# Full-width convolution products, an unswapped sine product with a cast on ScalarE, and an interleaved mixing stage

## The edit

In the convolution, x gets three chunks of zeros ahead of it, written by VectorE, and each of the four products of a head takes 128 columns, with zeros where it took fewer before. In the rotary tables the sine table is stored unswapped (and the norm weights with it), so VectorE makes the sine product in one instruction, and GpSimd adds its halves crosswise in two. The cast of the weights to their high part goes from VectorE to ScalarE. In the mixing stage, each of TensorE's two mixing products of a pair is followed by the gate and up products of a tile of the next pair, the last product of a pair moves behind the next pair's transposes, the transposed choice goes to another PSUM tensor, and the order on VectorE and GpSimd follows.

```diff
-        for j, (lo, hi) in enumerate(((cos, cos), (neg, sin), (cos, cos), (neg, sin))):
+        for j, (lo, hi) in enumerate(((cos, cos), (sin, neg), (cos, cos), (sin, neg))):
...
-    xr = sb("xr", [P, KC, NS, NB])
+    xr = sb("xr", [P, 2 * KC - 1, NS, NB])
...
+            dve.memset(xr[:, 0:KC - 1], 0.0).then_inc(lead_made, 1)
...
+            pe.wait_ge(lead_made, 1)
...
-                    last = pe.matmul(yps[:, s % BANKS, d * NB:KC * NB].rearrange("p (c b) -> p c b", b=NB),
+                    last = pe.matmul(yps[:, s % BANKS, 0:KC * NB].rearrange("p (c b) -> p c b", b=NB),
                                      toep[:, s, d * P:(d + 1) * P],
-                                     xr[:, 0:KC - d, bass.ds(i * RING + s, 1), :].rearrange("p c o b -> p c (o b)"),
-                                     start=(d == 0), stop=(d == KC - 1))
+                                     xr[:, KC - 1 - d:2 * KC - 1 - d, bass.ds(i * RING + s, 1), :]
+                                     .rearrange("p c o b -> p c (o b)"), start=(d == 0), stop=(d == KC - 1))
...
# mix_phase, TensorE: the order of a pair before
-                for s in S2: (gate and up of this pair) .then_inc(proj0_done, 1)
-                for s in S2: (wait zm_ready) transpose to ps
-                for s in S2: (wait zmT_kept) low-rank product into pb
-                for s in S2: (wait x1_ready) mixing product
-                for s in S2: (wait y1d_kept, y1T_kept, y1l_kept) rank products, then W products
# and after
+            def body(it, first, last):
+                for s in S2:
+                    pe.wait_ge(zm_ready, it * 2 + s + 1)
+                    if not first:
+                        pe.wait_ge(y1h_kept, it * 2 + s - 1)
+                    pe.transpose(pt[0:E0 * R0, s, 0:P], zm[:, s, :], k.c("ident")).then_inc(zmT_done, 1)
+                if not first:
+                    hidden(it - 1, 1, False)
+                for s in S2:
+                    pe.wait_ge(zmT_kept, it * 2 + s + 1)
+                    pe.matmul(pb[:, s, :], zmT[:, s, :], lb0[:], start=False, stop=True).then_inc(base0_done, 1)
+                for s in S2:
+                    mixed(it, s, first)
+                    if not last:
+                        gate_and_up(it + 1, s, 1 if first else 2)
+                ranks(it, 0, first, last)
+                hidden(it, 0, first)
+                ranks(it, 1, first, last)
...
# mix_phase, VectorE after: x1 of both tiles, keep(it-1, 1), then for each tile copies(it, s) and gates(it+1, s), then keep(it, 0)
...
# project_phase, ScalarE
+            def cast(g, c):
+                act.wait_ge(wraw_in[c], g * 16 + 16)
+                if c == 0 and (not isinstance(g, int) or g >= 2):
+                    act.wait_ge(proj_done, (g - 1) * TILES)
+                act.copy(wh[:, bass.ds(g % 2, 1), c, :].rearrange("p o n -> p (o n)"), wraw[:, c, :]).then_inc(whigh, 1)
...
+                    if t < KC and more:
+                        cast(j + 2, t)
...
# project_phase, VectorE
-                dve.tensor_copy(high, wraw[:, c, :]).then_inc(whigh, 1)
                 dve.wait_ge(whigh, g * KC + c + 1)
...
-                    for o in range(2):
-                        last = dve.tensor_tensor(dst2[:, :, o], src2[:, :, 1 - o],
-                                                 bc(sinw[:, t, o * HD // 2:(o + 1) * HD // 2], 1, HH), ALU.mult)
-                    last.then_inc(parts_ready, 1)
+                    dve.tensor_tensor(qs[:, t % 2, :].rearrange("p (g d) -> p g d", d=HD), src, bc(sinw[:, t], 1, HH), ALU.mult)\
+                        .then_inc(parts_ready, 1)
...
# project_phase, GpSimd
-                    pool.tensor_tensor(qc[:, t % 4, :], qc[:, t % 4, :], qs[:, t % 2, :], ALU.add).then_inc(sum_ready, 1)
+                    for o in range(2):
+                        last = pool.tensor_tensor(cos_part[:, :, o], cos_part[:, :, o], sin_part[:, :, 1 - o], ALU.add)
+                    last.then_inc(sum_ready, 1)
```

More of the change, by code:

```diff
@@ L291, in s4_phase @@
     toep_in = [k.sem(f"toep_in{s}") for s in range(RING // 2)]
-    conv_done, conv_kept, early_in = k.sem("conv_done"), k.sem("conv_kept"), k.sem("early_in")
+    conv_done, conv_kept, early_in, lead_made = (k.sem(n) for n in ("conv_done", "conv_kept", "early_in", "lead_made"))
     rotary = Rotary(k, sb)
@@ L306, in _ @@
             rotary.load(sp)
-            sp.dma_start(xr[:], dram["x_rev"]).then_inc(u_in, 16)
+            sp.dma_start(xr[:, KC - 1:], dram["x_rev"]).then_inc(u_in, 16)
             for src, dst in k.early.items():
@@ L474, in peeled, with ends_peeled @@
         body(i, False)
+def ends_peeled(eng, n, body):
+    body(0, True, False)
+    with eng.Fori(1, n - 1) as i:
+        body(i, False, False)
+    return body(n - 1, False, True)
 def mix_phase(k):
@@ L535, in _, with pieces @@
             pool.wait_ge(ys_ready, 2)
[L536 to L541, removed]
-                    for s in S2:
[L543 to L548, removed]
+            def pieces(it, s):
+                at = it * 2 + s + 1
+                tile = k.y0T[:, :, bass.ds((it * 2 + s) * P, P)]
+                pool.wait_ge(proj0_done, at - 2)
+                pool.tensor_copy(ysh[:, s], tile).then_inc(ysh_ready, 1)
+                lone_wait(pool, ysh_ready, at, passed)
+                pool.tensor_tensor(ysl[:, s], tile, ysh[:, s].bitcast(F32), ALU.subtract).then_inc(ys_ready, 1)
+            def body(it, first, last):
+                if not last:
+                    for s in S2:
+                        pieces(it + 1, s)
+                if first:
+                    for c in range(KC):
+                        pool.wait_ge(w1h_ready, c + 1)
+                        pool.tensor_tensor(w1l[:, c, :], w1t[:, c, :], w1h[:, c, :].bitcast(F32), ALU.subtract)\
+                            .then_inc(w1l_ready, 1)
                 for s in S2:
@@ L556, in body, with gate_and_up @@
                     pool.tensor_tensor(x1b[:, s], x1[:, s], b1[:], ALU.add).then_inc(x1b_ready, 1)
-            peeled(pool, TILES // 2, body)
+            ends_peeled(pool, TILES // 2, body)
         @block.tensor
         def _(pe):
[L561 to L574, removed]
+            def gate_and_up(it, s, round):
+                at = it * 2 + s + 1
+                pe.wait_ge(ys_ready, at)
+                if round >= 1:
+                    pe.wait_ge(x1_ready, at - 2)
+                if round >= 2:
+                    pe.wait_ge(hx_kept, at - 4)
+                for c in range(KC):
+                    for n, (y, w) in enumerate(((ysh, gzh), (ysh, gzl), (ysl, gzh))):
+                        pe.matmul(ps[:, s, 0:NGZ], y[:, s, c, :], w[:, c, :], start=(c == 0 and n == 0),
+                                  stop=(c == KC - 1 and n == 2))
+                for c in range(KC):
+                    for n, (y, w) in enumerate(((ysh, wuph), (ysh, wupl), (ysl, wuph))):
+                        last = pe.matmul(pb[:, s, :], y[:, s, c, :], w[:, c, :], start=(c == 0 and n == 0), stop=False)
+                last.then_inc(proj0_done, 1)
@@ new lines, in mixed @@
+            def mixed(it, s, first):
+                if first:
+                    pe.wait_ge(bd_ready, 1)
+                pe.wait_ge(x1_ready, it * 2 + s + 1)
+                mixer = bd[:].rearrange("p t b d -> p (t b d)")[:, bass.ds((it * 2 + s) * P, P)]
+                for c in range(KC):
+                    last = pe.matmul(pt[:, s, c * P:(c + 1) * P], x1[:, s, c * P:(c + 1) * P], mixer,
+                                     start=True, stop=True)
+                last.then_inc(y1T_done, 1)
@@ new lines, in ranks @@
+            def ranks(it, s, first, last):
+                at = it * 2 + s + 1
+                if first:
+                    pe.wait_ge(w1_in, 80)
+                if not last:
+                    pe.wait_ge(zm_ready, at + 2)
+                pe.wait_ge(y1d_kept, at)
+                for c in range(KC):
+                    pe.matmul(ps[:, s, 192:192 + NH1], y1d[:, s, c, :], a1h[:, c, :], start=(c == 0), stop=(c == KC - 1))
+                pe.wait_ge(y1T_kept, at)
+                for c in range(KC):
+                    pe.matmul(ps[:, s, 256:256 + R1], y1T[:, s, c, :], a1w[:, c, :], start=(c == 0), stop=(c == KC - 1))
@@ new lines, in hidden @@
+            def hidden(it, s, first):
+                if first:
+                    pe.wait_ge(w1l_ready, KC)
+                pe.wait_ge(y1l_kept, it * 2 + s + 1)
+                for c in range(KC):
+                    for n, (y, w) in enumerate(((y1h, w1h), (y1h, w1l), (y1l, w1h))):
+                        last = pe.matmul(ph[:, s, :], y[:, s, c, :], w[:, c, :], start=(c == 0 and n == 0),
+                                         stop=(c == KC - 1 and n == 2))
+                last.then_inc(h_done, 1)
@@ L575, in body @@
+            def body(it, first, last):
                 for s in S2:
                     pe.wait_ge(zm_ready, it * 2 + s + 1)
```

(97 more changed lines are left out.)

## What the kernel has to compute

```python
# layer 0: a convolution along 512 positions of each sequence, for 32 heads, then a one-of-four expert layer
y = irfft(rfft(u, n=2 * L) * rfft(K, n=2 * L))[..., :L] + u * D[:, None]     # L = 512
y = y * mask
logits = y @ gate_w.T + expert_bias;  one_hot = argmax(logits)
x = x + y @ W_up.T + (lora_B . (lora_A . y) of the chosen expert)            # gate, up, low rank
# layer 1: 32 x 32 mixing matrix per sequence, then a product with W and low-rank parts
y1 = einsum('bct,bcd->bdt', x, weights[condition])
H = y1 @ W.T + b;  z = y1 @ A;  ...
# layer 3: rotary q and k
q = rmsnorm(x @ Wq.T, q_norm_w);  k = rmsnorm(x @ Wk.T, k_norm_w);  v = x @ Wv.T
rope(t) = concat([t1 * cos - t2 * sin, t2 * cos + t1 * sin])                 # t1, t2: halves of 128
```

## Baseline

| What | Value |
|---|---|
| Median of 3 runs | 1710.8 us |
| Profiled execution, its time / its span | 1710.68 us / 1708.9 us |
| Mean granted TensorE clock | 0.955 |
| Busy: TensorE / VectorE / ScalarE / GpSimd | 1527.7 / 1022.8 / 648.3 / 715.2 us |
| Convolution products on TensorE | 58.3 to 113.2 us |
| First gate product of pair 0 / 1 / 2 | 115.9 / 146.5 / 176.1 us |
| First product of the first projection | 343.9 us |
| GpSimd's sum, each, 80 of them | 1.657 us |

### Profiler output for the unedited kernel

The page is one execution under the profiler, slowest core; times in us unless marked ns, Lnnn a source line. Parts: engine busy times, 40 slices in busy tenths (PEclk is TensorE's granted clock), DMA queues, the critical chain, the costliest instruction groups (busy, mean ns, idle before and its releaser), DMA issues. The chain is left out here.

```text
span 1708.9 us, 31803 instructions
## 1 busy us (share of the span) xinstructions
PE 1527.7 (89%) x8884; PEld 1308.4 (77%) x8884; DVE 1022.8 (60%) x2596; ACT 648.3 (38%) x1774; POOL 715.2 (42%) x757
## 2 busy tenths in 40 slices
PE   0799959899986999999989899969999999899898
PEld 0787746677766899899878677748998999788787
DVE  8423335448965777677644469846776777534453
ACT  1001012235553555555521145535555555412211
POOL 7704120005455666666600034555666666300200
PEclk9997968899998999999999999979999999999899
DMA  2540020051006767677611321036777777521111
GB/s 104 177 157 0 0 73 26 31 178 38 25 0 181 208 203 208 199 208 207 198 53 49 130 75 46 5 91 184 204 206 201 205 206 206 155 75 40 70 41 37
DMA packets 177443, 200.83 MB, mean 118 GB/s; under 512 B 25747, under 2 KB 133427, under 8 KB 176116
## 3 DMA queue, kind: packets, MB, share of 16 engines
q1 hardware_dynamic: 150372, 118.30, 22.5%
q0 software_dynamic: 27024, 81.95, 16.6%
HBM read 189.59 MB, written 10.57 MB: 117 GB/s over the span
## 5 line engine op out<-in xcount | busy, mean ns | idle before, releaser
L1329 PE MATMUL ops<-pT,vb 128*128 128x128 f32 x2560 | 327.4, 275 | 0.0
L1329 PEld LDWEIGHTS ops<-pT,vb 128*128 128x128 f32 x2560 | 305.8, 192 | 3.1
L1287 POOL DMA_INDIRECT vb<-in_vrows,vidx x256 | 244.5, 955 | 127.7 <-issue 73.2
L1361 ACT COPY pT<-tps 128x640 f32<-128x640 f32 x256 | 177.3, 693 | 305.7 <-PE tps L1317 303.5
L1410 DVE CUSTOM_DVE_ANT_0 smin<-sps,mask 128x576 f32<-128x576 f32 x256 | 194.0, 758 | 160.6 <-PE sps L1306 150.6
L1193 POOL TENSOR_TENSOR qc<-qc,qs 128x512 f32<-128x512 f32 x80 | 132.6, 1657 | 327.7 <-DVE qs L1175 327.7
L1282 POOL DMA_INDIRECT kqb<-in_kpages,kidx x192 | 184.7, 962 | 99.2 <-POOL kidx L1275 50.2
L1372 ACT ACTIVATE pm<-smin,low 128x544 f32<-128x544 f32 x256 | 192.3, 751 | 32.5 <-DVE low L1410 32.0
L1304 PE MATMUL sps<-kqb 128*128 128x288 f32 x512 | 172.7, 419 | 31.1 <-DMA kqb<-in_kpages 25.6
L1061 PE MATMUL pq<-wh,x3h 128*128 128x512 f32 x384 | 158.6, 413 | 14.3 <-DVE wl L1144 14.3
L1316 PE MATMUL tps<-cst,pm 128*128 128x128 f32 x1024 | 153.9, 273 | 0.8 <-DVE pm L1424 0.8
(11 more groups left out here) (318 smaller groups left out, 2644.7 us busy)
## 6 DMA issues: line engine op xcount, KB each, us to landing
kqb<-in_kpages SPq DMA_DIRECT2D x832, 64.0 KB
wraw<-in_wqkv SPq DMA_DIRECT2D x48, 256.0 KB, 3.2
toep<-scratch_kpad SPq DMA_DIRECT2D x16, 512.0 KB, 3.8
worw<-in_wo SPq DMA_DIRECT2D x32, 256.0 KB, 2.6
rtab<-scratch_ropetab SPq DMA_DIRECT2D x2, 2048.0 KB, 11.0
scratch_vnew<-qc SPq DMA_DIRECT2D x16, 256.0 KB, 2.0
vb<-in_vrows,vidx POOLq DMA_INDIRECT x256
vb<-scratch_vnew SPq DMA_DIRECT2D x64, 64.0 KB
```

Of the source, the lines that this page charges most:

```text
L1287: pool.indirect_dma_start(vb[:, s, c, :], None, vrows, bass.IndirectOffsetOnAxis(vidx[:, s, c:c + 1], 0)).then_inc(v_in[s], 16)
L1329: last = pe.matmul(ops[:, us, 0:P], vb[:, s, c, h * HD:(h + 1) * HD], pT[:, us, c * P:(c + 1) * P], start=(c == 0), stop=(c == VC))
L1361: act.copy(pT[:, us, :], tps[:].rearrange("p j n -> p (j n)")[:, 0:(VC + 1) * P]).then_inc(pT_kept, 1)
```

## Expected

TensorE was taken to bound the kernel where the change acts, by its record count and clock. The sum was 1710.8 - 18 (convolution) - 14 (mixing stage) - 4 (projections) = 1674.8 us; predicted 1675 us, between 1655 and 1699.

## Timing with the edit

Faster: a run takes 2.7% less time than it did.

The kernel takes 1663.66 us (median of 4 runs, 1660.25 to 1666.69) against 1709.32 us before (median of 4). The ratio is 0.9728, with a 95% interval of 0.9701 to 0.9756: faster by 2.7%. The profiled execution has a span of 1662.5 us (before: 1708.9 us), 46.4 us less. The stages part these 46.4 us as follows; each length runs between the first instructions named, in the two traces.

The account below looks back on a forecast made before the run.

Parts of the forecast that it names:

- TensorE's pace is the bound, and the convolution ran at the low clock: Where the change acts, TensorE's record count and clock set the time; the convolution's 256 records, 0.214 us each, run at 1.2 GHz.
- the even pace of the heads: Convolution: wider products add nothing visible at the present pace, as VectorE takes a head every 1.7 us whatever the widths.
- 18 us off the convolution: Convolution: fuller products raise the clock after a few microseconds; at 0.12 to 0.14 us a record, 54.8 us become about 36.
- loads close behind: Convolution: the Toeplitz loads follow close behind the faster records, at 0.12 to 0.14 us a record.
- 14 us off the mixing stage: Mixing stage, 118 us for four pairs: filled gaps bring a pair from nearly 30 us to about 22 to 24.
- the thin work that the forecast wanted to fill: Mixing stage: in each pair's chain through three engines TensorE is thin, then falls to half clock; next pair's products fill gaps.
- 4 us off the projections: Projections, two stages of about 150 us: VectorE loses work, but TensorE stands still only 1.2 us in 40; 4 us in all.
- The rival, 1716 us: Convolution clock stays low; waits on split sum and casts add 0.2 us to each of 80 rotated tiles; slower: chance 0.03.

## Review

### Why the prediction was right, and where its terms missed

Forecast were 1675 us (1655 to 1699), in three terms off 1710.8 us; measured was 1663.7 us, 2.7% less than before. The direction and the range held; two terms were too large and one was far too small. That the total came within 11 us is partly luck: the two excesses, 5.3 us, hid part of the 11.4 us that were missing in the third.

The gain has three causes of about one size: the convolution at the high clock (15.2 us up to the first gate product), the weight casts off VectorE in the projections (15.4 us) and the filled gaps of the mixing stage (11.3 us). Each was run alone: against the kernel before, the padded convolution took 13.7 us less, the interleaved mixing stage 16.0 us and the cast on ScalarE 16.5 us (differences of medians). That is 46.1 us together, and the full change took 45.7 us less.

**TensorE's pace is the bound, and the convolution ran at the low clock: right.** The forecast took the 0.214 us of a convolution record for the low clock, 1.2 GHz, though the profile's granted clock said 1.00 for that stretch, because the next products started 0.21 us apart and then 0.11 us apart. Two other traces settle it: with the mixing stage alone changed, and with the sine product alone changed, the same 256 records took the same 54.8 us at a granted clock of 0.50. With 128 columns in every product a head took 1.70 us at first, as before, and 0.89 us from the fourth on. So the extra columns cost nothing at the low clock; the forecast's own ground for this, the even pace of the heads, could not show it, since every head has the same four widths. That more columns bring the high clock, and not something else of the padding, another kernel shows: with the narrow products left alone and a useless product of 384 columns added to each head, the narrow records ran at twice their pace from the third head on, and the kernel with that extra work was no slower (ratio 0.9971). The Trainium skill, "TensorE: Matmul & The Clock Gate", section "What's actually happening", says that the array's clock is passed at half or full rate by how busy the array has been. The traces agree on the two rates; they also show the old convolution at the lower one to its end, through 54.8 us of records without a break.

**18 us off the convolution: 15.4 us measured.** The products took 39.4 us where 36 us were forecast. Two waits for Toeplitz blocks, 0.8 and 4.4 us, which the forecast saw only as "loads close behind", and some records at the low clock behind the second cost the rest: a 2 MB write of the rotary table runs at the same time as the loads, which a convolution at half the pace had slack for. With that write held back the same products took 31.5 us without a wait, but TensorE then stood still 6.2 us ahead of the next product, 3.4 us more than in the full change. With the padding alone 18.1 us were gained up to the first gate product.

**14 us off the mixing stage: 11.3 us measured.** A pair takes 21.7 us once it runs (forecast: 22 to 24), at full granted clock with TensorE all but never idle (19.79 us in 20). What missed is the time up to the second mixing product, 28.1 us: the first pair's low-rank product and first mixing product and the next pair's first gate and up products all ran at half clock. Why the clock falls just there wasn't tried. With the new mixing stage behind the old convolution the stage was 98.8 us long instead of 104.1 us, of which 3.7 us lie in that stretch and most of the rest in products near the end that ran at half clock in one and at full clock in the other. Whether the padded convolution causes this is open: the old mixing stage, unchanged, took 112.8 to 118.3 us in five profiled executions, a spread as large as the difference, and the gains of the parts run alone add up to that of the whole. For the thin work that the forecast wanted to fill it cited a window of 8.5 us at half clock, but TensorE is busy in all of it; the idle time lies ahead of it.

**4 us off the projections: 15.4 us measured. This is the step that failed.** The forecast read from one window that TensorE stood still only 1.2 us in 40, and took 4 us for all that could be won in two stages of about 150 us. The same rate over both stages already gives 9 us, and the window was a good one: from the first to the last large product of both projections TensorE stood still 11.8 us before and 0.7 us after. Busy time by window from the first to the last large product of the first projection, before and after (window, length, PE, PEld, DVE, ACT, POOL, PEclk, DMA share, GB/s):

```profile
343.90:501.70 157.80, 151.92 (x719) 122.54 (x720) 116.42 (x239) 79.69 (x396) 63.01 (x38) 0.98 0.18 62
...
314.70:464.60 149.90, 149.41 (x719) 123.44 (x720) 96.97 (x177) 90.91 (x418) 75.75 (x76) 0.98 0.19 65
```

The trace of before names the wait: in each projection TensorE's transposition waited 10 times, 5.6 us in all, for VectorE's scale product (waits, 344 to 502 us, kernel before):

```profile
PE ptq L1072 <- DVE qc L1156: 5.6, 10, 0.8
```

With the cast alone moved this wait is gone. A further 4.1 us went out of the busy time of the same records, since the end of a matmul is modelled and short waits between records can hide in it; the record counts show both together, 195 in 40 us before and 202 after. Why VectorE comes late is read in its tiles with a split of the weights into high and low part (timeline of VectorE and GpSimd, kernel before):

```profile
383.76 1.51 DVE L1142 CAST wh<-wraw 128x512 fp32r<-128x512 f32 x1
...
387.40 1.66 POOL L1193 TENSOR_TENSOR qc<-qc,qs 128x512 f32<-128x512 f32 x1 [2.42 <-DVE qs L1175]
387.84 1.51 DVE L1142 CAST wh<-wraw 128x512 fp32r<-128x512 f32 x1
389.38 0.69 DVE L1144 TENSOR_TENSOR wl<-wraw,wh 128x512 fp32r<-128x512 f32 x1
389.99 0.17 DVE L1168 RECIPROCAL ri<-rt 128x4 f32<-128x4 f32 x1
390.08 0.66 DVE L1171 TENSOR_TENSOR qc<-pq,rtab 128x512 f32<-128x512 f32 x1
390.66 0.75 DVE L1175 TENSOR_TENSOR qs<-pq,rtab 128x256 f32<-128x256 f32 x2
391.32 0.68 DVE L1156 TENSOR_TENSOR qc<-qc,ri 128x512 f32<-128x512 f32 x1
```

Such a tile takes VectorE 4.08 us (from cast to cast) where TensorE needs 3.18 us (its tiles after the change start 3.18 us apart). Four such tiles come in a row, in four of the groups of each projection: VectorE falls 4 x 0.9 = 3.6 us behind. The buffers take up part of it, by an estimate 1.6 us if the measured 7.9 us are parted evenly over the four groups, and TensorE waits for the rest. With the cast moved to ScalarE and nothing else changed in the projections, they gained 15.2 us of the 15.4 us; ScalarE makes it in 0.62 us. So the cast on VectorE is the cause, and the sine product adds nothing measurable once it is gone. With the cast left where it was, the new sine product and the sum in two halves also gained 7.8 us: the cast took 0.95 us instead of 1.51 us, the subtraction behind it 0.42 us more, the sine product 0.06 us less, and a tile with a split 3.89 us instead of 4.08 us. The two are remedies for the same wait.

**The rival, 1716 us, with the clock low in the convolution and slower sums and casts: fell on both counts.** The convolution's clock rose, as above. GpSimd's two half sums take 1.81 us for one of 1.66 us, 2.26 us beside a split, and it still waits for VectorE; that lies within the tile's 3.18 us, and so does ScalarE's cast.

**The routing stage, 2.7 us less, was not forecast** and isn't explained by the change. In the traces of the six experiments it took 112.0 to 114.6 us, and 109.9 us only in the profiled execution of the full change. Its 400 records were busy 82.4 us there, at a granted clock of 0.84, against 85.0 us at 0.81 before, so it is time at the high clock and not less work; why is open. It is 2.7 of the 46.4 us, and I count it to no part.

### What to carry to other kernels

Read idle time over a whole stage, not from its best window. Where TensorE looks busy all the time, count its records per microsecond against the same records elsewhere in the trace: that shows both a low clock and short waits that the busy share hides. To see whether a helper engine holds it back, compare the helper's period in its heaviest tiles, not on average, with TensorE's, and multiply by how many such tiles come in a row. Here more columns in the same products cost nothing at the low clock (1.70 us a head) and took nearly half off once the clock rose (0.89 us), so padding is worth a trial where records run at half pace; but the faster stage then met a transfer that it used to leave behind. And compare a stage's length over several executions before its neighbour is blamed for a difference: an unchanged one varied by 5.5 us here.

### What the hardware showed that I had not expected

The granted clock read 1.00 over the convolution in the trace of before and in that with the cast alone moved, and 0.50 in those with the mixing stage alone and the sine product alone changed, though the same records took 54.8 us in all four: the records' distance was right, and the column was wrong in two of them.

VectorE's cast of 128 x 512 took 0.42 us with GpSimd idle, 1.51 us beside one sum of GpSimd of 1.66 us, and 0.95 us beside two sums of half the size. The Trainium skill, "SBUF — State Buffer", section "Who interferes with whom", says that a cast in the mode with two ports and a GpSimd instruction exclude each other for a whole instruction, whoever comes first; the three times agree with it, though no row names the mode: the cast above, beside one sum, ends 0.3 us behind it (389.35 and 389.06 us). After the change VectorE's subtraction took 1.23 us beside GpSimd's second half sum, against 0.69 us alone.

The profiled executions begin the convolution between 55.3 and 59.0 us from the start of the span, and the two earliest have nothing in their change that explains it; that is 3.7 us where 46.4 us were to be explained; comparing stages by their own first and last instructions avoids it.
